# Channel attention: squared norms from the diagonal of each unit's own gram, not from squares made on GpSimd

## What was changed

The norms are no longer made of squares. The gram of a unit is computed alone (`dots_ready`), VectorE multiplies it by a diagonal matrix that holds -0.5 and stores the result (`dg`), and TensorE adds, for each batch, ones x dg and dg x ones to the same bank. GpSimd's four squares go; beside the two matmuls of its gram, each batch had four for the norms and now has two. The order of TensorE's and VectorE's work in the channel stage changes with it, and GpSimd makes one more constant at the start.

```diff
@@ -167,7 +167,8 @@
         wogc = sb("wogc", [P, D])
         g2b = sb("g2b", [P, D])
         mask = sb("mask", [P, D])
-        nhalf = sb("nhalf", [P, D])
+        ones_d = sb("ones_d", [P, D])
+        half_i = sb("half_i", [P, D])
 
         UNITS, UB = B // 2, 2
         UT = UB * T
@@ -175,7 +176,7 @@
 
         h2T = qrys_all[:, 0:B * N].rearrange("p (u x) -> p u x", u=UNITS)
         tT = qrys_all[:, B * N:2 * B * N].rearrange("p (u x) -> p u x", u=UNITS)
-        sqc = keys_all[:, 0:B * N].rearrange("p (u x) -> p u x", u=UNITS)
+        dg = keys_all[:, 0:B * D].rearrange("p (k d) -> p k d", d=D)
         tn = sb("tn", [P, TILES, D])
         qc = expo_all[:, B * N:2 * B * N].rearrange("p (u x) -> p u x", u=UNITS)
         lg = sb("lg", [P, B, D])
@@ -258,7 +259,7 @@
                 "keys_ready qrys_ready stT_ready stack_read keys1_read logits_ready exp_ready pv_done o_read "
                 "oT_ready on_ready onTp_ready onT_ready proj_ready x1_ready scaled_ready",
 
-                "xn2_dve xn2_act x2T_ready h2T_ready qc_ready qc_copied sqc_ready gram_ready lg_ready at_ready "
+                "xn2_dve xn2_act x2T_ready h2T_ready qc_ready qc_copied dots_ready dg_ready gram_ready lg_ready at_ready "
                 "atn_ready wp_ready wp_copied wpp_ready wpp_copied x2_ready y_ready",
 
                 "tn_dve tn_act tTp_ready tT_ready rl_ready rmx_ready re_ready oh_ready rank_ready pos_ready "
@@ -375,7 +376,10 @@
                 pool.affine_select(out=m[:, :], in_=m[:, :], compare_op=ALU.not_equal, fill=1.0, base=0,
                                    pattern=[[-1, P]], channel_multiplier=1).then_inc(s("ident_ready"), 1)
             link(pool.memset(ones[:, :], 1.0))
-            pool.memset(nhalf[:, :], -0.5).then_inc(s("consts_ready"), 1)
+            pool.memset(ones_d[:, :], 1.0).then_inc(s("consts_ready"), 1)
+            link(pool.memset(half_i[:, :], 0.0))
+            pool.affine_select(out=half_i[:, :], in_=half_i[:, :], compare_op=ALU.not_equal, fill=-0.5, base=0,
+                               pattern=[[-1, P]], channel_multiplier=1).then_inc(s("consts_ready"), 1)
 
             for p in range(2):
                 link(pool.memset(vaug[p][:, :, :, DH:32], 0.0))
@@ -472,16 +476,10 @@
                     sum_pieces(b + 2)
 
             steps(pool, link, 6, step)
-            def square_qc(u):
-                pool.wait_ge(s("qc_copied"), u + 1)
-                pool.tensor_tensor(sqc[:, u, :], qc[:, u, :], qc[:, u, :], ALU.mult).then_inc(s("sqc_ready"), 1)
-
             for g in range(2):
                 pool.wait_ge(s("x1_ready"), GT // T * (g + 1))
                 pool.tensor_tensor(xin[:, GT * g:GT * g + GT, :], x1[:, GT * g:GT * g + GT, :],
                                    xin[:, GT * g:GT * g + GT, :], ALU.add).then_inc(s("scaled_ready"), 1)
-                square_qc(2 * g)
-                square_qc(2 * g + 1)
 
             pool.wait_ge(s("tn_seeded"), 1)
             newton(slice(1, 2), slice(0, GT), "tn_scaled")
@@ -941,11 +939,19 @@
             dve.wait_ge(s("chan_weights"), 16 * 6)
             dve.tensor_scalar(cols[:, 5:6], cols[:, 4:5], 2.0 / N ** 0.5, None, ALU.mult)
             dve.tensor_tensor(wogc[:, :], wogc[:, :], g2b[:, :], ALU.mult)
-            dve.wait_ge(s("consts_ready"), 9)
+            dve.wait_ge(s("consts_ready"), 10)
             link(dve.tensor_scalar(minus8[:, :], iota8[:, :], float(E), None, ALU.subtract))
 
             def batches(x, u):
                 return x[:, UB * u:UB * u + UB]
+
+            def diagonal(u):
+
+                dve.wait_ge(s("dots_ready"), u + 1)
+                dve.tensor_tensor(batches(dg, u)[:, :, :],
+                                  banks[2 * u][:, 0:UB * D].rearrange("p (k d) -> p k d", d=D),
+                                  half_i[:, :].unsqueeze(1).broadcast_to([P, UB, D]), ALU.mult)\
+                    .then_inc(s("dg_ready"), 1)
 
             def mask_and_max(u):
                 dve.wait_ge(s("gram_ready"), u + 1)
@@ -1027,11 +1033,15 @@
             scale_and_shift(0, mvB, GT, TILES)
             dve.wait_ge(s("scale2_ready"), 2)
             norm2(2)
+            diagonal(0)
+            diagonal(1)
             mask_and_max(0)
             mask_and_max(1)
             over_sum(0)
             over_sum(1)
+            diagonal(2)
             copy_wpp(0)
+            diagonal(3)
             mask_and_max(2)
             result(0)
             copy_wpp(1)
@@ -1265,7 +1275,7 @@
             steps(pe, None, 0, step)
 
             pe.wait_ge(s("chan_weights"), 16 * 6)
-            pe.wait_ge(s("consts_ready"), 9)
+            pe.wait_ge(s("consts_ready"), 10)
 
             def from_rows(u, by_dve, by_act, src, done):
 
@@ -1294,12 +1304,17 @@
                     o = banks[2 * u][:, k * D:k * D + D]
                     at_t = lambda t: slice((k * T + t) * D, (k * T + t) * D + D)
                     for t in range(T):
-                        pe.matmul(o, qc[:, u, at_t(t)], qc[:, u, at_t(t)], start=(t == 0), stop=False)
-                    if k == 0:
-                        pe.wait_ge(s("sqc_ready"), u + 1)
-                    for t in range(T):
-                        pe.matmul(o, nhalf[:, :], sqc[:, u, at_t(t)], start=False, stop=False)
-                        i = pe.matmul(o, sqc[:, u, at_t(t)], nhalf[:, :], start=False, stop=(t == T - 1))
+                        i = pe.matmul(o, qc[:, u, at_t(t)], qc[:, u, at_t(t)], start=(k == 0 and t == 0), stop=False,
+                                      skip_group_check=True)
+                i.then_inc(s("dots_ready"), 1)
+
+            def norms(u):
+
+                pe.wait_ge(s("dg_ready"), u + 1)
+                for k in range(UB):
+                    o = banks[2 * u][:, k * D:k * D + D]
+                    pe.matmul(o, ones_d[:, :], dg[:, UB * u + k, :], start=False, stop=False, skip_group_check=True)
+                    i = pe.matmul(o, dg[:, UB * u + k, :], ones_d[:, :], start=False, stop=True, skip_group_check=True)
                 i.then_inc(s("gram_ready"), 1)
 
             def attn_wo(u):
@@ -1364,6 +1379,8 @@
             project_o(m)
             gram(0)
             gram(1)
+            norms(0)
+            norms(1)
 
             pe.wait_ge(s("x1_ready"), B)
             x2T(2)
@@ -1372,11 +1389,13 @@
             project_c(2)
             attn_wo(1)
             wv_attn_wo(0)
+            gram(2)
             project_c(3)
-            gram(2)
+            gram(3)
             apply_c(0)
+            norms(2)
             wv_attn_wo(1)
-            gram(3)
+            norms(3)
             apply_c(1)
             attn_wo(2)
             wv_attn_wo(2)
```

## The computation

```python
def _channel_diffusion(x, Wqk, Wv, Wo, tau):
    b, n, d = x.shape                       # n = 256 tokens, d = 128
    qk = (x @ Wqk).transpose(0, 2, 1).reshape(b, CH, dh, n)
    v = (x @ Wv).transpose(0, 2, 1).reshape(b, CH, dh, n)
    dot = jnp.einsum('bhcn,bhdn->bhcd', qk, qk)
    q2 = jnp.sum(qk * qk, axis=-1)
    logits = (2.0 * dot - q2[..., :, None] - q2[..., None, :]) / math.sqrt(n)
    attn = jax.nn.softmax(logits * tau, axis=-1)
    out = jnp.einsum('bhcd,bhdn->bhcn', attn, v)
    return out.reshape(b, d, n).transpose(0, 2, 1) @ Wo

x = x + _token_diffusion(_layernorm(x, ln1_w, ln1_b), ...) * gamma1
x = x + _channel_diffusion(_layernorm(x, ln2_w, ln2_b), ...) * gamma2
# then x + expert(layernorm(x)) * probability of the chosen expert
```

## Where the time went without the edit

| what | value |
|---|---|
| median of 3 runs | 267.56 us (266.54 to 268.49) |
| span of the profiled execution | 265.7 us |
| busy over the span | PE 194.4, PEld 145.3, DVE 174.6, ACT 143.8, POOL 97.3 us |
| busy from 130 to 145 us | PE 13.43, DVE 9.04, ACT 7.31, POOL 4.40 us |
| busy from 155 to 160 us | PE 5.00, DVE 1.96, ACT 1.48, POOL 1.04 us |
| busy from 160 to 165 us | PE 3.79, DVE 3.95, ACT 1.26, POOL 0 us |
| granted TensorE clock | 1.00 from 134 to 150 us; 0.62, 0.50, 0.50, 0.67 in the four microseconds from 150 to 154; 1.00 from 154 to 170 |
| chain that ended last, by engine | PE 50%, DVE 23%, POOL 10%, issue 8% |

### Its profile

The page is one execution under the profiler, slowest core; times in us unless marked ns, Lnnn a source line. Parts: engine busy times, 40 slices in busy tenths (PEclk is TensorE's granted clock), DMA queues, the critical chain, the costliest instruction groups (busy, mean ns, idle before and its releaser), DMA issues.

```text
span 265.7 us, 5842 instructions
## 1 busy us (share of the span) xinstructions
PE 194.4 (73%) x1728; PEld 145.3 (55%) x1744; DVE 174.6 (66%) x581; ACT 143.8 (54%) x245; POOL 97.3 (37%) x160
## 2 busy tenths in 40 slices
PE   0056499999999999999798597565100399999991
PEld 0034163656565656554387597455100399999981
DVE  4997978777777776855739528875740167777771
ACT  2022358888888888878780732341040057676660
POOL 8915715141414141440005030303775025444452
PEclk9999999999999999999999899965555589999997
DMA  2999100000000000000000000000492343333100
GB/s 63 238 284 352 38 2 0 2 2 2 0 0 0 0 0 2 2 0 0 4 4 0 0 2 0 0 1 21 150 210 100 81 107 95 86 101 96 40 17 0
DMA packets 12884, 13.97 MB, mean 53 GB/s; under 512 B 2732, under 2 KB 9903, under 8 KB 12864
## 3 DMA queue, kind: packets, MB, share of 16 engines
q1 hardware_dynamic: 10784, 10.03, 13.9%
q0 software_dynamic: 1504, 3.17, 3.7%
q10 hardware_dynamic: 576, 0.53, 0.8%
HBM read 9.36 MB, written 4.81 MB: 53 GB/s over the span
## 4 chain that ended last, share of the span: by engine, by line
PE 50%; DVE 23%; POOL 10%; issue 8%; ACT 3%; DMA 3%; POOLq 1%; DVEq 1%; SPq 1%; ACTq 0%
PE psum L1187 8%; PE psum L1415 8%; PE psum L1406 7%; PE psum L1165 6%; POOL slots L493 6%; PE psum L1175 6%; PE psum L1143 3%; PE psum L1201 2%; POOL stackA L409 2%; PE psum L1286 2%; DVE ri L725 2%; PE psum L1215 1%; DMA xin<-in_x 1%; ACT arena L526 1%; DVE bn L862 1%
## 5 line engine op out<-in xcount | busy, mean ns | idle before, releaser
L526 ACT ACTIVATE arena<-psum 128x1024 f32<-128x1024 f32 x64 | 63.6, 1029 | 7.8 <-PE psum L1175 7.8
L1175 PE MATMUL psum<-arena 128*128 128x512 bf16 x113 | 33.7, 391 | 4.4 <-issue 3.8
L503 POOL DMA_INDIRECT out<-arena x23 | 22.6, 983 | 35.4 <-DVE arena L1105 35.4
L1187 PE MATMUL psum<-arena,vaug 128*32 128x256 f32 x512 | 34.3, 385 | 0.0
L1415 PE MATMUL psum<-w2s,hj 128*128 x184 | 26.2, 286 | 0.8 <-ACT hj L679 0.6
L1406 PE MATMUL psum<-tTj,w1j 128*128 128x128 f32 x184 | 26.2, 289 | 0.0
L1406 PEld LDWEIGHTS psum<-tTj,w1j 128*128 128x128 f32 x184 | 24.0, 204 | 0.2
L1415 PEld LDWEIGHTS psum<-w2s,hj 128*128 128x128 f32 x184 | 22.7, 194 | 2.4 <-issue 1.7
L493 POOL DMA_INDIRECT slots<-rec,pos x16 | 16.7, 1041 | 17.4 <-DVE pos L1025 12.8
L679 ACT ACTIVATE hj<-hpre 128x512 f32<-128x512 f32 x23 | 14.5, 631 | 15.5 <-DVE hpre L1094 12.6
L1399 PE MATMUL psum<-ident,tj 128*128 128x128 f32 x23 | 6.8, 295 | 21.9 <-DVE tj L1113 21.9
(11 more groups left out here) (209 smaller groups left out, 437.6 us busy)
## 6 DMA issues: line engine op xcount, KB each, us to landing
arena<-slots SPq DMA_DIRECT2D x23, 129.0 KB
w1s<-in_w SPq DMA_DIRECT2D x1, 2048.0 KB, 16.7
xin<-in_x SPq DMA_DIRECT2D x1, 768.0 KB, 5.2
slots<-padrec SPq DMA_DIRECT2D x5, 129.0 KB, 5.0
slots<-padrec ACTq DMA_DIRECT2D x4, 129.0 KB, 4.0
b2b<-in_b SPq DMA_DIRECT2D x1, 512.0 KB, 4.6
out<-arena POOLq DMA_INDIRECT x23
xin<-in_x SPq DMA_DIRECT2D x1, 256.0 KB, 2.9
```

The lines of the kernel that those rows point to most:

```text
L503: pool.indirect_dma_start(out_rows, bass.IndirectOffsetOnAxis(ap=recj[:, j, IDENT:].bitcast(I32), axis=0), oj[:, j, :], None, bounds_check ...
L526: act.activation(expo[j % 4][:, :, :, :].rearrange("p t e n -> p t (e n)"), lg_view(j % 2), ACT.Exp).then_inc(s("exp_ready"), 1)
L1175: i = pe.matmul(logit_banks[j % 2][t][:, :], keysT[p][:, j, t * P:t * P + P], qrysT[p][:, j, :, :].rearrange("p e n -> p (e n)"), start=Tr ...
L1187: i = pe.matmul(pv_bank[32 * jj:32 * jj + 32, (g % 2) * N:(g % 2) * N + N], vaug[p][:, t, 4 * g + jj, :], expo[(2 * g + jj // 2) % 4][:, t ...
```

## Measured

Change in run time: +2.3%.

The changed kernel takes 274.51 us (273.64 to 274.80) against 267.65 us for the kernel before on the same chip: ratio 1.0229, 95% interval 1.0187 to 1.0270, 6.9 us slower by the medians. Forecast were 270.0 us and a range up to 272.6.

The account below looks back on a forecast made before the run. No single engine was taken to bound the channel stage: TensorE and VectorE hand work back and forth in program order. Terms 1.1 + 0.9 + 0.5 = +2.5 us on 267.56 gave 270.0 us, range 267.2 to 272.6.

Parts of the forecast that it names:

- The clock was counted as even: Channel stage, first half: TensorE's drop to granted clock 0.50 at 151 to 153 comes earlier, over norms instead of projections; even.
- First half, +1.1 us: Channel stage: transposes slip behind a diagonal and two units' norms, 0.5 + 2 x 0.89, less 1.1 us from VectorE's earlier release.
- Second half, +0.9 us: Channel stage: unit 2's mask read moves from 157.98 to about 159.6; VectorE becomes the limit, its third result slips 0.9 us.
- Start, +0.5 us: Kernel start: GpSimd's extra memset and select precede the memset that releases VectorE's shift at 10.9; everything slips 0.5 us.
- The strongest way to the other side: VectorE's earlier release and 1.8 us less on TensorE both reach the end, norms hidden; the kernel ends at 265.5 us.

## Review

### Why the prediction was wrong

Main cause: TensorE's granted clock. The change takes matmuls away and puts the norms behind a product on VectorE, so TensorE stood idle for 5.55 us in the first half of the channel stage and was thinly used late in the second. The clock fell to half in three stretches of the stage where the kernel before had one. With the idle time of both kernels filled by products that nobody reads, the distance between them shrank from 6.9 to 3.0 us (267.65 to 274.51 us without filler, 266.11 to 269.10 with it), and inside the channel stage from 6.4 to 2.0 us (38.48 against 32.08 us without filler, 32.89 against 30.89 us with it, from VectorE's last residual of the token stage to its last of the channel stage). So 4.4 us of the stage's 6.4 are the clock, by one profile of each kernel, and 3.9 of the 6.9 us by the medians.

- *The clock was counted as even.* This is the step that failed: a term put at nothing that measured 4.4 us. The argument was that the longer idle stretch would only bring the known half-clock stretch (150 to 154 us) forward, over norms instead of projections. That stretch did come early, over norms that cost 0.43 us each instead of 0.22. But it was not moved, it was multiplied: the clock rose at 152 us, fell again from 155 to 159 us, over the projection and the gram of unit 2 and the products with the weights between them, and once more from 169 to 176 us. In the changed kernel the three cost 1.9, 1.6 and 2.1 us (changed against changed with all filler: the distance between them is 1.9 us at the first product of the weights, 3.5 us at the residual of unit 1 and 5.6 us at the end of the stage). In the kernel before, filler gives 1.2 us in all.
- *The third stretch also exposed hidden work.* Before, units 2 and 3 were applied while GpSimd computed the inverse roots of the first half's rows, and VectorE was done with unit 2 by the time that ended (170.2 us). With the applications at half clock, GpSimd ended at 175.1 us, VectorE got the result of unit 2 only at 175.62 us, and its statistics then delayed everything behind. With the old norms put back in units 2 and 3 alone, the clock stayed at full from 168 to 173 us and the stage was 3.7 us shorter.
- *First half, +1.1 us.* Forecast from the norms ahead of the transposes, 0.5 + 1.8 us, less 1.1 us that VectorE is released sooner (the terms give 1.2). Right at full clock: 1.2 us up to the first product of the weights with both kernels filled (12.10 against 10.93 us from VectorE's last residual of the token stage). The earlier release is in the trace too: GpSimd's residual add starts 0.51 us after the last residual of the token stage instead of 1.60 us, and a VectorE product of 128x128 that took 0.46 us at the end of GpSimd's squares takes 1.66 us beside that add and ends with it. The Trainium skill, "GPSIMD Engine Reference", section "Specifications", says that GpSimd's SBUF interfaces are shared with VectorE, with contention where VectorE's instruction has two SBUF inputs; the 1.66 us product has two, and the trace agrees for this add, while the squares held the same product up far less.
- *Second half, +0.9 us.* Forecast from the mask of unit 2 coming 1.6 us later and VectorE becoming the limit. Right in size at full clock: 2.0 - 1.2 = 0.8 us. On the way there the mask slipped by 3.0 us and not by 1.6 (20.14 against 17.14 us from the same start, both kernels filled); 1.0 us of that was made good, since VectorE went from it to the residual of unit 1 in 4.5 us without a wait, where it took 5.5 us before and waited 0.9 us for TensorE. As run, the half alone (old norms in units 0 and 1) left the stage 4.3 us above the kernel before. What is above the 0.8 us goes with the clock: at half from 150 until after 156 us, where the kernel before has 150 to 154, and again from 167 to 173 us.
- *Start, +0.5 us.* VectorE's shift, blocked by GpSimd's memset, ends at 11.5 instead of 10.9 us: +0.6 us, as forecast. It seems to reach the channel stage, which is entered at 139.50 to 140.30 us in the five profiles with the new constant made early and at 138.77 to 139.34 us in the three without. That it reaches the end isn't shown: with the constant made late the ratio was 1.0228 against 1.0229, and the intervals are too wide for 0.6 us.
- The strongest way to the other side, less matmul time and an earlier VectorE reaching the end, did not happen: even at full clock the changed kernel was the slower by 3.0 us. That activity is what the clock follows shows in one run: 24 matmuls more, ahead of the first norms, removed two stretches at half clock and 3.4 us of the stage. The Trainium skill, "TensorE: Matmul & The Clock Gate", section "Part 1: The HAM clock gate", says: "the default state is throttled, and activity releases the throttle." The trace agrees.

Left open: how much of the clock's share belongs to each single wait, since the filler was placed by hand; and the start's share of the whole. The norms put behind the transposes of units 2 and 3, with nothing else changed, were not tried.

### What to carry to other kernels

Where TensorE hands work to another engine and back, a change that removes matmuls can cost more in clock than it saves in work: look up the granted clock in the windows around the change, and price every TensorE row behind a new idle stretch at half clock, also those several microseconds later. To learn what a reordering costs by itself, fill the idle stretches of both kernels with matmuls that nobody reads and compare those; here that split 6.4 us of a stage into 2.0 of order and 4.4 of clock. Such filler is also a cheap repair where the operands lie ready: it made the untouched kernel 1.5 us faster.

### What the runs showed of the hardware

- The clock fell not only after TensorE stood still (in the changed kernel from about 145 us, idle since 142) but also after it was thinly busy: with the first idle stretch filled it was busy for 3.9 of the 6 us from 159 to 165 us, and the granted clock was 0.52 from 165 to 172 us. Busy time alone doesn't foretell it: the kernel before was busy for 4.8 us in the same window and kept 1.00 up to 170 us, while with the old norms in units 0 and 1 TensorE was busy for 4.8 us there too, and the clock was 0.50 from 168 to 173 us.
- Two of the kernels have a wide spread of times: 268.07 to 272.66 us with the first stretch filled and 268.13 to 273.51 us with the old norms in units 0 and 1, against 265.36 to 267.12 us for the kernel before with all filler. Within the ten runs with the first stretch filled the time goes with the clock: mean granted clock 0.916 and 0.917 in the two shortest, 0.900 to 0.901 in the three longest.
